# Another order for the steps of layer 0, and 12 constant products in place of 30, in a four-layer graph kernel

### Which function is being tuned?

```python
def L0(adj, emb, attn):                      # attention over the neighbours
    e = leaky_relu(emb @ attn[:d] + (emb @ attn[d:]).T, 0.2)
    e = e + where(adj > 0, 0.0, -1e9)
    return softmax(e, axis=1) @ emb
def L1(X, adj): ...                          # L2 the same: maximum over the neighbours, 0 without one
def L3(x, adj, W, a):                        # as L0, on h = x @ W
    h = x @ W
    e = leaky_relu((h @ a[:F])[:, None] + (h @ a[F:])[None, :], 0.2)
    return softmax(where(adj > 0, e, -9e15), axis=1) @ h
x = layernorm(x + L0(adj, x, L0_gnn_attn)); x = layernorm(x + L1(x, adj))
x = layernorm(x + L2(x, adj));              x = layernorm(x + L3(x, adj, W, a))
```

### What does the change do?

The three tables get another order, and the constant products ahead of group 3's scores fall from 30 to 12. No step is added or left out. On VectorE the first half of group 0's decoding goes from tile 5 to 3, and its index ahead of search 8; group 1's index goes behind group 0's scores and weights, which come one and two tiles earlier; group 1's turn, scores and weights go from tiles 28 and 29 to 26 and 27; group 0's `nat` and `norm` leave their place ahead of `rank2` and come after searches 26 and 27; the first half of group 3's decoding goes from after search 31 to after search 29; `split1` goes from ahead of group 3's classes to behind its ranks. On TensorE group 0's `back_a` and `back_b` go from tile 23 to 25 and 26, `back_a` behind `places2` and ahead of `permute2`. On ScalarE group 0's `norm` goes from tile 25 to 31 while VectorE has its part after search 27.

```diff
--- before.py
+++ after.py
@@ -121,19 +121,19 @@
 STEPS = {0: 15, 1: 7, 2: 7, 3: 16}
 
 
-DVE_AFTER = {5: ["half_decode0"], 6: ["join_rows0"], 7: ["rest_decode0", "classes0", "rank0"], 8: ["index0"], 9: ["lone_a0", "lone_b0"], 
-             11: ["pack0"], 13: ["turn0"], 15: ["decode1", "lone_d0", "classes1"], 16: ["rank1"], 17: ["index1", "score0"], 18: ["lone_a1", "pack1"], 
-             19: ["lone_b1", "weigh0"], 21: ["split0"], 22: ["splitb0"], 23: ["decode2", "classes2", "nat0", "norm0", "rank2"], 
-             25: ["index2", "lone_a2", "lone_d1"], 27: ["lone_b2", "pack2"], 28: ["score1"], 29: ["turn1", "weigh1"], 31: ["half_decode3",
-                  "rest_decode3", "split1", "classes3", "rank3", "splitb1", "index3", "lone_d2", "lone_a3", "score2", "lone_b3", "weigh2", "nat1",
-                  "norm1", "turn2", "split2", "pack3", "splitb2", "turn3", "lone_d3", "score3", "weigh3", "nat2", "late_score3", "late_weigh3",
-                  "split3", "splitb3", "late_split3", "norm2", "late_splitb3", "norm3"]}
-PE_AFTER = {7: ["places0", "permute0"], 8: ["packs0"], 10: ["lone_a0"], 15: ["lone_c0"], 16: ["places1"], 17: ["permute1"], 18: ["packs1", "score0"], 
-            19: ["lone_a1"], 21: ["weigh0"], 23: ["back_a0", "back_b0"], 24: ["places2", "lone_c1"], 25: ["permute2"], 27: ["lone_a2"], 
-            28: ["packs2"], 29: ["score1"], 31: ["weigh1", "lone_c2", "places3", "permute3", "back_a1", "score2", "lone_a3", "packs3", "back_b1",
-                  "weigh2", "lone_c3", "back_a2", "score3", "back_b2", "weigh3", "late_weigh3", "back_a3", "back_b3", "late_back3"]}
-ACT_AFTER = {13: ["lone_b0"], 20: ["score0"], 22: ["lone_b1"], 23: ["split0"], 25: ["norm0"], 29: ["lone_b2"], 30: ["score1"], 
-             31: ["split1", "score2", "lone_b3", "norm1", "split2", "score3", "late_score3", "split3", "late_split3", "norm2", "norm3"]}
+DVE_AFTER = {3: ["half_decode0"], 6: ["join_rows0"], 7: ["rest_decode0", "classes0", "rank0", "index0"], 8: ["lone_a0"], 11: ["lone_b0"], 
+             13: ["turn0", "lone_d0"], 14: ["pack0"], 15: ["decode1", "classes1"], 16: ["rank1", "score0"], 17: ["weigh0", "index1", "lone_a1"], 
+             21: ["lone_b1"], 22: ["pack1", "split0"], 23: ["decode2", "splitb0", "classes2", "lone_d1", "rank2"], 24: ["index2", "lone_a2"], 
+             26: ["lone_b2", "turn1", "score1", "pack2", "nat0"], 27: ["weigh1", "norm0"], 29: ["half_decode3"], 31: ["rest_decode3", "classes3",
+                  "rank3", "split1", "index3", "lone_d2", "lone_a3", "splitb1", "lone_b3", "score2", "weigh2", "nat1", "norm1", "turn2", "split2",
+                  "pack3", "splitb2", "lone_d3", "turn3", "score3", "weigh3", "late_score3", "late_weigh3", "nat2", "split3", "splitb3",
+                  "late_split3", "norm2", "late_splitb3", "norm3"]}
+PE_AFTER = {7: ["places0"], 8: ["permute0", "lone_a0", "packs0"], 13: ["lone_c0"], 16: ["places1"], 18: ["score0", "permute1"], 
+            19: ["weigh0"], 21: ["lone_a1", "packs1"], 23: ["lone_c1"], 25: ["places2", "back_a0", "permute2"], 26: ["packs2", "lone_a2", "back_b0"], 
+            27: ["score1"], 29: ["weigh1"], 31: ["lone_c2", "places3", "permute3", "lone_a3", "packs3", "back_a1", "score2", "back_b1", "weigh2",
+                  "lone_c3", "back_a2", "score3", "back_b2", "weigh3", "late_weigh3", "back_a3", "back_b3", "late_back3"]}
+ACT_AFTER = {13: ["lone_b0"], 19: ["score0"], 23: ["lone_b1", "split0"], 29: ["score1"], 31: ["norm0", "lone_b2", "split1", "lone_b3", "score2",
+                  "norm1", "split2", "score3", "late_score3", "split3", "late_split3", "norm2", "norm3"]}
 
 
 def steps_after(order, t):
@@ -1040,7 +1040,7 @@
                     elif step == "score":
                         if g == G - 1:
                             pe.wait_ge(searched, T)
-                            stay_busy(banks[1], 30)
+                            stay_busy(banks[1], 12)
                         unpack_dst(0, g)
                     elif step == "weigh":
                         sums(g, W0)
```

### Where does the old version spend its time?

One profiled execution on the slowest core, in us unless ns is written; L12 is line 12 of the kernel. 1 busy time (PEld: TensorE's weight loads), 2 busy tenths in 40 slices (PEclk: granted clock), 3 DMA queues, 4 the chain that ended last, 5 costly groups with the idle time before them and its releaser, 6 DMA issues.

```text
span 891.3 us, 10631 instructions
## 1 busy us (share of the span) xinstructions
PE 447.6 (50%) x3731; PEld 371.9 (42%) x3742; DVE 480.8 (54%) x1782; ACT 242.9 (27%) x374; POOL 567.8 (64%) x648
## 2 busy tenths in 40 slices
PE   1536668968799844070808022222226105750967
PEld 0113345836687734070808022222224104740947
DVE  5575487997896643838383324242424404168174
ACT  4756666682030400101010102020202005152520
POOL 4304757657575057777777477777774777777772
PEclk9877799998899968585858555655558657875979
DMA  8999999983132022323232212222221222223231
GB/s 357 425 404 401 401 411 407 340 319 77 41 74 41 25 58 53 78 52 77 54 77 52 58 51 68 62 68 60 71 58 53 52 54 56 54 53 77 55 74 45
DMA packets 36504, 117.96 MB, mean 132 GB/s; under 512 B 10456, under 2 KB 22496, under 8 KB 32096
## 3 DMA queue, kind: packets, MB, share of 16 engines
q1 hardware_dynamic: 17696, 79.29, 22.6%
q0 software_dynamic: 18176, 37.76, 18.7%
q10 hardware_dynamic: 576, 0.20, 0.1%
HBM read 106.61 MB, written 10.60 MB: 131 GB/s over the span
## 4 chain that ended last, share of the span: by engine, by line
POOL 41%; PE 19%; issue 16%; DMA 13%; DVE 7%; ACT 4%; SPq 0%; ACTq 0%; DVEq 0%; POOLq 0%
POOL big L661 22%; POOL work L661 18%; DMA work<-in_adj_dram 11%; PE bank L972 5%; PE bank L1008 4%; ACT work L747 3%; PE bank L1120 2%; PE bank L886 2%; PE bank L1038 2%; PE bank L1148 2%; PE bank L907 1%; DMA work<-table,index 1%; DVE sel_mem L1304 1%; PE bank L985 1%; PE bank L913 0%
## 5 line engine op out<-in xcount | busy, mean ns | idle before, releaser
L661 POOL DMA_INDIRECT big<-table,index x305 | 295.6, 969 | 167.1 <-issue 91.2
L661 POOL DMA_INDIRECT work<-table,index x239 | 231.0, 967 | 79.0 <-issue 72.6
L747 ACT ACTIVATE work<-work 128x4096 bf16<-128x4096 uint32 x32 | 115.6, 3614 | 51.3 <-DMA work<-in_adj_dram 43.1
L732 ACT ACTIVATE deviation<-variance 128x6 f32<-128x6 f32 (+2 forms) x30 | 6.1, 203 | 372.3 <-DVE variance L1527 372.3
L886 PE MATMUL bank<-work,fold_w 128*128 128x512 bf16 x245 | 72.6, 447 | 1.0 <-issue 0.6
L1077 PE MATMUL bank<-ranked,sel_mem 128*128 128x128 f32 x512 | 59.6, 280 | 10.7 <-DVE sel_mem L1581 10.7
L1077 PEld LDWEIGHTS bank<-ranked,sel_mem 128*128 128x128 f32 x512 | 59.3, 197 | 11.2 <-DVE sel_mem L1581 11.2
L1064 PE MATMUL bank<-big,to_row 128*128 128x128 f32 x96 | 17.8, 368 | 82.1 <-DMA big<-table,index 49.6
L1064 PE MATMUL bank<-work,to_row 128*128 128x128 f32 x96 | 21.4, 420 | 70.5 <-DMA work<-table,index 70.5
L1064 PEld LDWEIGHTS bank<-big,to_row 128*128 128x128 f32 x96 | 17.2, 281 | 82.6 <-DMA big<-table,index 50.0
L972 PE MATMUL bank<-big,shifts 128*128 128x128 f32 (+1 forms) x290 | 45.3, 319 | 12.5 <-ACT big L820 10.8
(11 more groups left out here) (270 smaller groups left out, 1025.8 us busy)
## 6 DMA issues: line engine op xcount, KB each, us to landing
work<-in_adj_dram SPq DMA_DIRECT2D x32, 2048.0 KB, 13.8
big<-table,index POOLq DMA_INDIRECT x305, 2.6
work<-table,index POOLq DMA_INDIRECT x239, 2.6
table<-record SPq DMA_DIRECT2D x1, 2112.0 KB, 16.8
table<-ranked SPq DMA_DIRECT2D x8, 258.0 KB, 4.6
sel_mem<-in_x_dram SPq DMA_DIRECT2D x1, 2048.0 KB, 9.2
table<-work SPq DMA_DIRECT2D x4, 390.0 KB, 2.8
table<-record SPq DMA_DIRECT2D x4, 384.0 KB, 3.1
```

What stands on the lines that cost most here:

```text
L661: pool.indirect_dma_start(out=got[:, slot, :], out_offset=None, in_=table, in_offset=bass.IndirectOffsetOnAxis(ap=ap, axis=0)).then_inc(la ...
L747: nc.scalar.activation(mask_buf[t % 2], adj_buf[t % 3].bitcast(U32), ACT.Copy, accum_out=row_sum[:, t:t + 1]).then_inc(masked, 1)
```

### What were the times without the change?

| | |
|---|---|
| median of 3 runs | 893.9 us (892.09 to 895.98) |
| the profiled execution | 893.05 us, span 891.3 us |
| busy: PE, PEld, DVE, ACT, POOL | 447.6, 371.9, 480.8, 242.9, 567.8 us |
| DMA rate, 0 to 150 us / 240 to 891 us | about 400 / 46 to 62 GB/s |
| last mask on ScalarE ends | 205.7 us |
| last group of layer 0 gathered by GpSimd | 236.4 to 283.6 us |
| first gather of layer 1 | 319.3 us |

### Faster or slower?

The kernel now needs 0.61% less time.

| | before | after |
|---|---|---|
| median | 893.36 us (891.72 to 895.98, 6 runs) | 888.06 us (885.93 to 891.13, 6 runs) |
| profiled execution, span | 893.05, 891.3 us | 885.93, 884.1 us |
| first gather of group 3 | 236.42 us | 232.63 us |
| unpack of group 3's scores on TensorE | 280.29 us | 274.52 us |
| first matmul of layer 1 | 314.56 us | 308.79 us |

The ratio of the times is 0.9939, 95% interval 0.9916 to 0.9962: the kernel is faster by 0.6%, about 5.4 us (3.4 to 7.5). In the two traces 3.8 us are there when group 3's gathers begin, 5.8 us when layer 1 begins and 7.2 us at the end; the last 1.4 us arise in layers that the change doesn't touch, in one execution of each kernel.

The account below looks back on a forecast made before the run. Group 3's index, gathers, scores, sums and turn back were taken to set the end of layer 0; 2.1 us from fewer constant products plus 2 us from earlier gathers, about -4 us, gave 890.0 us, range 885.5 to 896.0.

Parts of the forecast that it names:

- an earlier start of group 3's gathers: GpSimd's first gather of group 3 in layer 0, at 236.4 us before, was to come 2 us earlier.
- the shorter run of constant products: TensorE ahead of group 3's scores: twelve products take 2.7 us where 30 took 6.64 us; about 2.1 us go.
- the masks: Masks stalled behind group 0's turn back; removing this stall was to help start group 3's gathers earlier; no size of its own.
- half a decoding: Half of a decoding was to be taken off the way to group 3's gathers; no size of its own.
- the 4.70 us wait for group 1's packed weights: VectorE's 4.70 us wait was to be taken off the way to group 3's gathers.
- group 1's index came at 138.7 us: Group 1's index, now behind group 0's scores and weights, was to come about 12 us later.
- its last gather was issued at 183.46: Group 1's last gather on GpSimd was to be issued near 187.
- its rows were there at 191.27: Group 1's gathered rows were to land between 189.5 and 195.
- the index followed 40.9 us behind: Group 3's index was to follow 43 us after group 1's landing: 232.5 to 238, likeliest 234.
- The "8 us" for group 0's landing: Group 0's gather, issued at 121.43 beside the loads and awaited until 130.51, served to estimate group 1's landing: 8 us.
- the wait of 9.68 us that GpSimd had before group 2: GpSimd's idle time before group 2's gathers, 9.68 us, was to be eaten by group 1's later index.
- The rival: Late gathers hold VectorE and folds 30 and 31; group 3's index 6 us later, 898 us; slower by over 0.5%: 0.13.

### Why was the prediction right, and where its steps were off?

The forecast was 890.0 us in a range of 885.5 to 896.0, as the sum of 2 us for an earlier start of group 3's gathers and 2.1 us for the shorter run of constant products. The kernel went from 893.36 to 888.06 us, a ratio of 0.9939 (0.9916 to 0.9962). Direction, place and range were right. The forecast gain of about 4 us lies inside the measured 3.4 to 7.5 us, so the missing 1.4 us aren't clear of the spread. The term for the constant products was sized against the schedule before and was too small for the one after; the measured start can't be told from the 2 us forecast. One item of the prediction's account, the masks, was worth less than its place suggests, and the move of TensorE's sums wasn't named in it.

**The main cause.** Two bottlenecks stood side by side behind the last tile of the matrix: TensorE was through with its list at 226.07 us and waited 0.91 us for VectorE's counts of group 3. The change shortened both, and cut the constant products that would have hidden part of it. On VectorE a half decoding of group 3 moved ahead of the last searches; on TensorE the sums of group 1, 9.8 us, moved ahead of the last folds. In the old order with only these two moves (the sums ahead of the last fold) and 12 products in place of 30, the kernel took 886.95 us (ratio 0.9929, 0.9907 to 0.9951) and group 3's first gather came at 231.95 us; the whole new order has 888.06 us and 232.63 us, before it was 236.42 us. The 12 products alone, in the old order, gave 889.49 us (ratio 0.9965, 0.9951 to 0.9979), so about half of the gain is theirs. The other moves of the change are not needed for its gain.

**How much each of the two moves gives alone is open.** With the half decoding early, ahead of group 1's weights, and nothing else changed, the kernel took 890.41 us, 2.5 us less than before (1.2 to 3.9). Its trace has the gather at 236.71 us, no earlier than before: VectorE had the counts at about 225 us, but TensorE came to the places at 227.81 us. But that traced execution took 892.01 us, and VectorE had lost 1.96 us in it ahead of the moved step, behind a fold at a granted clock of 0.52; an estimate without this loss puts the gather at 234.8 us. So the step gives part of the gain alone, and TensorE's list limits it. The sums alone were not tried: that both engines have to be relieved for the whole gain is argued from the rows, while that both moves together with 12 products give it is measured. The prediction listed "half a decoding" and "the 4.70 us wait for group 1's packed weights" as things that are taken away; it did not say that TensorE's sums behind the last fold had to move for the second of them.

**Constant products: forecast 2.1 us, in the new order 3.4 us of waiting.** The forecast took the 2.26 us wait of the old order as the most that could go, and in the old order it was right: with 12 products alone that wait fell to 0.19 us. But the order brings the gathered rows 3.8 us earlier and TensorE to the constant products only 2.4 us earlier (271.42 against 273.81 us), so 30 of them would have been in the way longer. With the new order and 30 products VectorE waited 3.56 us, with 12 it waits 0.19 us, and the kernel with 30 took 891.42 us, 1.6 us less than before (0.2 to 3.0) where the new kernel gained 5.4 us. The times of single changes (1.6 us for the order, 3.1 us for the products) and of both (5.4 us) are too rough to show that they don't add; the waits show it. The price of a filler has to be worked out against the schedule after the change.

**Start of group 3's gathers: forecast 2 us earlier, measured 1.0 to 3.8 us.** Two executions of the old order have it at 236.42 and 234.95 us, two of the new at 232.63 and 233.91 us; between the means lie 2.4 us. The steps held: group 1's index came at 138.7 us, 10 us later, forecast 12; its last gather was issued at 183.46, forecast near 187; its rows were there at 191.27, forecast 189.5 to 195; and the index followed 40.9 us behind, forecast 43. The gather at 232.63 us was 1.4 us ahead of the likeliest 234. The "8 us" for group 0's landing are counted from the end of the issue; from its start at 121.43 us to 130.51 us they are 9.1 us.

**The late rows were a real wait, and curing it costs more.** VectorE waited 4.02 us for group 1's rows. With group 1's index placed ahead of group 0's scores that wait was gone and group 3's index was ready 1.7 us earlier, but the kernel took 891.11 us (ratio 0.9968, 0.9951 to 0.9985; the new kernel 0.9939): group 0's turn back ended later, GpSimd waited 14.06 us for its buffer, and its own 35 gathers of group 2, at 1.25 us and more each, then set the start of group 3. In the new kernel the late index of group 1 fills the wait of 9.68 us that GpSimd had before group 2, as forecast, and costs nothing there.

**Group 0's turn back.** The prediction counted "the stall of the masks behind group 0's turn back" among what is removed. Put back where it was, with its normalisation, the kernel took 889.12 us (ratio 0.9958, 0.9941 to 0.9975; the new kernel 0.9939): 1.7 us by the ratios, and within the uncertainty none. With it put back the last mask ended at 209.3 us, 5.8 us later than in the new kernel (203.5), and VectorE waited 0.87 and 0.98 us for the last two folds, but group 3's first gather came only 2.2 us later (234.80 us): a little over a third of the masks' lateness reached it.

**The rival.** Late rows that hold VectorE and through it the last folds (898 us) did occur as a wait, 4.02 us long, but the rows were there at 191.3 us, inside the 189.5 to 195 us that the sum already held, and VectorE's list behind them ran without the 4.70 us wait of before. The index of group 3 came 3.8 us earlier in that trace, not 6 us later.

### What carries over to other kernels?

Where two engines' fixed lists meet behind a common event (here the last tile), write down for each how long its list is from that event to the meeting; a step moved off the longer one gains at most down to the shorter, so look for one on each. Look for work ahead of the meeting that doesn't need the event: 9.8 us of sums for the previous group stood in front of it only by order. Re-size fillers such as constant matmuls after every reordering, and test a large reordering against its two or three smallest moves. Hold a trace against the times of its kernel: one whose execution is among the slowest can hide a gain that the times show.

### What did the runs show of the hardware?

- A gather that takes 2.6 us from issue to landing at the median took much longer beside the 2 MB loads: group 0's last, issued at 121.43 us at about 400 GB/s, was awaited until 130.51 us, and group 1's in the new kernel, issued at 183.46 us, until 191.27 us. In the trace of the kernel before the median from issue to landing was 8.2 us from 110 to 135 us, where the DMA engines moved 410 GB/s, and 2.6 us from 320 to 490 us, at 62 GB/s. The Trainium skill, page "DMA: Bandwidth & Descriptors", section "Queues, rings and completion order", says that each DMA engine takes turns between its queues packet by packet, which fits with rows that land late beside full queues. The same page, section "Anatomy of one DMA — SWDGE (gpsimd) path", puts the fixed cost of one DMA at about 2 us, mostly waiting for the confirmation of the last byte; the median of 2.6 us here is 0.6 us above it.
- TensorE's clock depends on what went before. With 12 products and then a gap of 2.87 us, the 96 matmuls of the turn back took 5.52 us at a granted clock of 1.00; after a gap of 4.08 us they took 6.76 us. The granted clock of 277 to 284 us was 0.79 there, a mean over both levels, 1.2 and 2.4 GHz:

```profile
277.00:284.00 7.00, 7.00 (x109) 7.00 (x110) 6.02 (x27) 0.28 (x1) 4.89 (x5) 0.79 0.21 46
```

So 12 products are not enough for every delay of the rows; in the new kernel the gap was 0.34 us and the turn back took 5.52 us. The last gap alone doesn't decide it: in the old order with the half decoding early, a fold behind a wait of only 1.76 us ran at a granted clock of 0.52 and took 3.51 us in place of 1.89 us. TensorE had been busy 1.54 of the 3.30 us ahead of it.
